# Second convolution: TensorE adds the own products and forms trace minus determinant in PSUM; VectorE writes the scaled logits in place

### What is the reference?

```python
forget_gate = jax.nn.sigmoid(x_ri @ Wf + bf + 2.0)
input_gate = jax.nn.sigmoid(x_ri @ Wi + bi)
delta = jax.nn.softplus(x_ri @ Wd + bd) * 0.1
...
Bx_r = Br * x_r - Bi_ * x_i
Bx_i = Br * x_i + Bi_ * x_r
inp_r = delta[..., :c] * input_gate[..., :c] * Bx_r
inp_i = delta[..., c:] * input_gate[..., c:] * Bx_i
...
Ah_r = Ar * h_r - Ai * h_i
Ah_i = Ar * h_i + Ai * h_r
return ((fg_r * Ah_r + inp_r, fg_i * Ah_i + inp_i), None)      # 16 times
...
logits = jnp.einsum('bsd,ed->bse', x, gate_w) + gate_b         # x: tokens, layer-normalized
probs = jax.nn.softmax(logits, axis=1)
vals, idx = jax.lax.top_k(probs.transpose(0, 2, 1), K)
```

### What was edited?

TensorE now forms two sums in PSUM, by multiplying float32 tiles with the identity or with a new negated identity and accumulating. The first, `complex_sum`, adds the four products `m_` into the bank `big`, in place of two VectorE instructions; it stands between the second and the third gate product. The second makes trace minus determinant in the bank half `beta`, in place of one VectorE instruction; it stands at the head of TensorE's step, and ScalarE takes the logarithm from there. `gf` now goes to SBUF, and `V2` to PSUM. The first two gate products wait for the semaphore `grown` in place of `soft`. VectorE writes the scaled logits straight into `logits`, which drops ScalarE's copy; the router's bias is added to the eight kept values at the end.

```diff
@@ -186,14 +187,15 @@
         taken[0] = rows_end
         gl = [carve(3, K, C) for _ in range(2)]
         bx = [carve(K, C) for _ in range(2)]
-        mu, ua = carve(K, C), carve(K, C)
+        gf, ua = carve(K, C), carve(K, C)
         m_, n_ = ([carve(K, CH) for _ in range(4)] for _ in range(2))
         tr, de = ([carve(K, CH) for _ in range(2)] for _ in range(2))
-        d2, d4, d8, V2, V4, V8, inv, y_, a0 = (carve(K, CH) for _ in range(9))
+        d2, d4, d8, V4, V8, inv, y_, a0 = (carve(K, CH) for _ in range(8))
+        V2 = bank[:, 6, K * C // 2:].rearrange("p (k c) -> p k c", k=K)
         big = psR.rearrange("p (k c) -> p k c", k=K)
         quad = psQ.rearrange("p (k c) -> p k c", k=K)
         pw, beta = (psCo[:, i * K * CH:(i + 1) * K * CH].rearrange("p (k c) -> p k c", k=K) for i in range(2))
-        rstd_e, scaled = carve(G * P // 2), carve(G * P // 2)
+        rstd_e = carve(G * P // 2)
         tsqT = tsq.rearrange("p k c -> p (k c)")
 
 
...
@@ -296,8 +298,8 @@
             return v.unsqueeze(2).broadcast_to([P, K, n])
 
 
-        V_OPS = ("m0", "u", "V2", "D", "p4", "V4", "p8", "V8", "p16", "x", "y", "nb", "b", "a0", "a", "ua", "gf",
-                 "mu_r", "mu_i", "hb", "h")
+        V_OPS = ("m0", "u", "V2", "p4", "V4", "p8", "V8", "p16", "x", "y", "nb", "b", "a0", "gf", "a", "ua",
+                 "hb", "h")
         AHEAD = ("m1", "m2", "m3", "m4", "bx_r", "bx_i", "s", "ff", "t", "d")
         OWN = ("p1", "p2", "p3", "p4")
 
...
@@ -904,12 +906,20 @@
 
             experts(0)
 
+            def complex_sum(products, done):
+                for half, w, v, first in ((re, negated, 1, True), (re, ident, 0, False), (im, ident, 2, True), (im, ident, 3, False)):
+                    mm = nc.tensor.matmul(big[:, :, half], w[:, :], products[v], start=first, stop=not first)
+                mm.then_inc(s[done], 1)
+
             def gates(st, k):
                 m, g = st.slot(k), 2 * NG + st.group(k)
                 pe.wait_ge(s["xT"], g + 1)
-                if st.on(k - 1):
-                    pe.wait_ge(s["soft"], st.group(k))
                 for w in range(3):
+                    if st.on(k - 1):
+                        pe.wait_ge(s["soft" if w == 2 else "grown"], st.group(k))
+                    if w == 2 and st.on():
+                        pe.wait_ge(s["own_did"], own_did(st, "p4"))
+                        complex_sum(m_, "mu_ps")
                     o = bank[:, GATES + w, :]
                     nc.tensor.matmul(o.rearrange("p (g q) -> p g q", g=G), ones16[:, :],
                                      bgtrio[:, w, :, :].rearrange("p b c -> p (b c)").unsqueeze(1).broadcast_to([PARTS, G, P]),
...
@@ -920,6 +930,12 @@
                 mm.then_inc(s["gates_ps"], 1)
 
             def conv1(st):
+                if st.on():
+                    if st.on(-1):
+                        pe.wait_ge(s["vector_did"], v_did(st, "ua", -1))
+                    pe.wait_ge(s["ahead_did"], ahead_did(st, "d"))
+                    nc.tensor.matmul(beta, ident[:, :], tr[st.slot()], start=True, stop=False)
+                    nc.tensor.matmul(beta, negated[:, :], de[st.slot()], start=False, stop=True).then_inc(s["det_ps"], 1)
                 if st.on(-1):
                     m, g = st.slot(-1), st.group(-1)
                     pe.wait_ge(s["rows_new"], NG + g + 1)
...
@@ -934,7 +950,7 @@
                 if st.on(-1):
                     pe.wait_ge(s["tT"], NG + g + 1)
                     if st.on(-2):
-                        pe.wait_ge(s["scaled"], g)
+                        pe.wait_ge(s["logits"], NG + g)
                     nc.tensor.matmul(psV, centred[:, :], tT.rearrange("p g i -> p (g i)"), start=True, stop=True)\
                         .then_inc(s["centred_ps"], 1)
                     pe.wait_ge(s["tsqT"], g + 1)
...
@@ -947,6 +963,9 @@
                     mm.then_inc(s["logits_ps"], 1)
                 if st.on(2):
                     gates(st, 2)
+                elif st.on():
+                    pe.wait_ge(s["own_did"], own_did(st, "p4"))
+                    complex_sum(m_, "mu_ps")
 
             pe.wait_ge(s["negated"], 1)
             pe.wait_ge(s["bias"], 3 * PARTS)
...
@@ -994,13 +1013,12 @@
                     act.wait_ge(s["logits_ps"], g)
                 nc.scalar.activation(tT.rearrange("p g i -> p (g i)"), psX, ACT.Identity).then_inc(s["tT"], 1)
 
-            def copy_logits(st, k, t):
-                g = (t - 1) * NG + st.group(k)
-                act.wait_ge(s["logits_ps" if t == 1 else "scaled"], g + 1 if t == 1 else st.group(k) + 1)
+            def copy_logits(st, k):
+                act.wait_ge(s["logits_ps"], st.group(k) + 1)
                 act.wait_ge(s["late_in"], 16 * LATE)
                 to = logits[:, :].rearrange("p (i j) -> p j i", j=N)[:, bass.ds(G * st.group(k), G), :]
-                nc.scalar.activation(to, (psS[1][:, 0:G * P // 2] if t == 1 else scaled).rearrange("p (g i) -> p g i", g=G), ACT.Identity,
-                                     bias=gbcol[:, t - 1:t]).then_inc(s["logits"], 1)
+                nc.scalar.activation(to, psS[1][:, 0:G * P // 2].rearrange("p (g i) -> p g i", g=G), ACT.Identity,
+                                     bias=gbcol[:, 0:1]).then_inc(s["logits"], 1)
 
             def copy_y(st, k, t):
                 m, g = st.slot(k), t * NG + st.group(k)
...
@@ -1235,10 +1254,8 @@
                 if st.on(2):
                     rstd(st, 2, 2, INPUT)
                 if st.on():
-                    act.wait_ge(s["vector_did"], v_did(st, "V2"))
+                    act.wait_ge(s["vector_did"], v_did(st, "p4"))
                     square(quad, V2)
-                    act.wait_ge(s["vector_did"], v_did(st, "D"))
-                    nc.scalar.activation(inv, inv, ACT.Ln, bias=2.0, scale=-2.0).then_inc(s["lnd"], 1)
                     act.wait_ge(s["lnd"], st.group() + 1)
                     nc.scalar.activation(inv, inv, ACT.Exp, scale=-1.0).then_inc(s["inv"], 1)
                 if st.on(-1):
...
@@ -1269,13 +1286,11 @@
                     nc.scalar.activation(gl[m], gl[m], ACT.Ln, bias=1.0).then_inc(s["logged"], 1)
                     act.wait_ge(s["logged"], st.group(1) + 1)
                     nc.scalar.activation(gl[m][:, 0:2, :, :], gl[m][:, 0:2, :, :], ACT.Exp, scale=-1.0).then_inc(s["gates"], 1)
-                if st.on(-2):
-                    copy_logits(st, -2, 2)
                 if st.on(-1):
                     g = st.group(-1)
                     act.wait_ge(s["logits_ps"], NG + g + 1)
                     if st.on(-2):
-                        act.wait_ge(s["scaled"], g)
+                        act.wait_ge(s["logits"], NG + g)
                     nc.scalar.activation(rstd_e, psV[:, G * P // 2:], ACT.Ln, bias=EPS_T).then_inc(s["ln_e"], 1)
                     act.wait_ge(s["ln_e"], g + 1)
                     nc.scalar.activation(rstd_e, rstd_e, ACT.Exp, scale=-0.5).then_inc(s["rstd_e"], 1)
...
@@ -1290,6 +1305,8 @@
                     m = st.slot(1)
                     square(quad, tr[m])
                     square(d2, de[m])
+                    act.wait_ge(s["det_ps"], st.group(1) + 1)
+                    nc.scalar.activation(inv, beta, ACT.Ln, bias=2.0, scale=-2.0).then_inc(s["lnd"], 1)
                     act.wait_ge(s["squared"], sq_did(st, "d2", 1))
                     square(d4, d2)
                     act.wait_ge(s["squared"], sq_did(st, "d4", 1))
...
@@ -1475,6 +1492,10 @@
                 dve.wait_ge(s["cand"], PIECES * (f + 1))
                 did(V.max(top, cand))
                 after("top")
+                if f == 0:
+                    did(V.tensor_copy(pack[:, 0:TOP], top))
+                else:
+                    did(V.tensor_scalar(pack[:, 0:TOP], top, gbcol[:, 1:2], None, ALU.add))
                 did(V.tensor_scalar(nmax, top[:, 0:1], -1.0, None, ALU.mult))
                 did(V.max_index(top_at, top, logits[:, :]))
                 after("top_at")
...
@@ -1599,22 +1620,23 @@
                     squared("t2")
                     dve.wait_ge(s["ahead_did"], ahead_did(st, "d"))
                     stt(V2, d_, -2.0, quad, ALU.mult, ALU.add)
-                    tt(inv, t_, d_, ALU.subtract)
                     after("V2")
+                    dve.wait_ge(s["lnd"], st.group() + 1)
                     tt(pw, t_, V2, ALU.mult)
                 if st.on(3):
                     sums(st, 3, 2, INPUT)
                 if st.on():
                     squared("V2q")
                     stt(V4, d2, -2.0, quad, ALU.mult, ALU.add)
-                    after("V4")
-                    tt(pw, pw, V4, ALU.mult)
                 if st.on(-2):
                     g = st.group(-2)
                     dve.wait_ge(s["rstd_e"], g + 1)
-                    dve.wait_ge(s["logits"], NG + g)
-                    V.tensor_tensor(scaled, psV[:, 0:G * P // 2], rstd_e, ALU.mult).then_inc(s["scaled"], 1)
-                if st.on():
```

(26 more changed lines are left out.)

### What does the profiler show before the change?

One profiled execution on the slowest core, in us unless ns is written; L12 is line 12 of the kernel. 1 busy time (PEld: TensorE's weight loads), 2 busy tenths in 40 slices (PEclk: granted clock), 3 DMA queues, 4 the chain that ended last, 5 costly groups with the idle time before them and its releaser, 6 DMA issues.

```text
span 1353.5 us, 23988 instructions
## 1 busy us (share of the span) xinstructions
PE 1046.1 (77%) x6235; PEld 800.7 (59%) x6297; DVE 1013.8 (75%) x1723; ACT 917.4 (68%) x1752; POOL 746.6 (55%) x835
## 2 busy tenths in 40 slices
PE   5999999987998898888866516677668677876634
PEld 4888888876777777777754314444445444544412
DVE  3766666763777777677654566999999999999993
ACT  4666666642788888788876665777776777777640
POOL 4333333322465545555440347887888788788701
PEclk9999999986999989899976656766766767667657
DMA  3222222222344334343338012222222222227400
GB/s 78 49 59 61 62 62 62 62 48 62 71 101 91 89 84 91 80 93 78 72 78 126 5 29 46 47 50 59 54 47 54 62 47 48 62 53 126 78 16 8
DMA packets 331059, 86.28 MB, mean 64 GB/s; under 512 B 325978, under 2 KB 330632, under 8 KB 331016
## 3 DMA queue, kind: packets, MB, share of 16 engines
q1 hardware_dynamic: 329784, 85.13, 29.3%
q0 software_dynamic: 512, 0.53, 0.2%
q10 hardware_dynamic: 720, 0.12, 0.0%
HBM read 60.30 MB, written 25.43 MB: 63 GB/s over the span
## 4 chain that ended last, share of the span: by engine, by line
PE 46%; ACT 18%; DVE 15%; issue 11%; POOL 6%; DMA 2%; ACTq 1%; DVEq 0%; POOLq 0%; SPq 0%
PE bank L749 9%; PE bank L728 8%; PE bank L919 7%; DVE bank L1581 4%; PE bank L695 3%; ACT L1106 3%; ACT L1105 3%; PE bank L738 3%; DVE zone L1584 3%; PE bank L659 3%; PE bank L714 3%; PE bank L705 2%; PE bank L914 2%; DVE bank L1584 2%; ACT logits L1002 1%
## 5 line engine op out<-in xcount | busy, mean ns | idle before, releaser
L524 POOL TENSOR_TENSOR zone<-zone 128x512 f32<-128x512 f32 x128 | 136.3, 1065 | 187.4 <-ACT zone L977 180.7
L534 POOL TENSOR_TENSOR zone<-zone 128x512 f32<-128x512 f32 x64 | 81.2, 1269 | 187.6 <-DVE zone L1409 187.6
L517 POOL TENSOR_TENSOR zone<-zone 128x512 f32<-128x512 f32 x128 | 140.5, 1097 | 78.6 <-DVE zone L1374 69.5
L919 PE MATMUL bank<-Wgblk,zone 128*128 128x128 f32 x768 | 178.5, 405 | 0.0
L919 PEld LDWEIGHTS bank<-Wgblk,zone 128*128 128x128 f32 x768 | 154.0, 298 | 37.1 <-issue 37.1
L728 PE MATMUL bank<-zone 64*128 64x128 f32 x1024 | 150.3, 288 | 12.1 <-issue 6.9
L728 PEld LDWEIGHTS bank<-zone 64*128 64x128 f32 x1024 | 125.6, 190 | 37.6 <-issue 37.6
L749 PE MATMUL bank<-zone 128*128 128x64 f32 x1024 | 131.6, 285 | 10.3 <-ACT zone L1030 10.3
L749 PEld LDWEIGHTS bank<-zone 128*128 128x128 f32 x1024 | 129.2, 205 | 11.4 <-ACT zone L1030 11.3
L1386 DVE TENSOR_REDUCE zone<-zone 128x8 f32<-128x512 f32 x128 | 86.9, 679 | 51.4 <-ACT zone L967 51.2
L967 ACT ACTIVATE zone<-zone 128x512 f32<-128x512 f32 x128 | 80.2, 627 | 61.0 <-POOL zone L517 60.9
(11 more groups left out here) (215 smaller groups left out, 2597.1 us busy)
## 6 DMA issues: line engine op xcount, KB each, us to landing
zone<-in_x SPq DMA_DIRECT2D x192, 128.0 KB, 2.4
zone<-x_d SPq DMA_DIRECT2D x128, 128.0 KB, 2.4
head_d<-zone SPq DMA_DIRECT2D x64, 128.0 KB, 2.0
zone<-head_d SPq DMA_DIRECT2D x64, 128.0 KB, 2.5
x_d<-zone SPq DMA_DIRECT2D x64, 128.0 KB, 2.1
out<-zone SPq DMA_DIRECT2D x64, 128.0 KB, 2.1
zone<-in_L_ffn_weight SPq DMA_DIRECT2D x8, 512.0 KB, 10.3
A<-in_L_ffn_weight SPq DMA_DIRECT2D x4, 512.0 KB, 6.6
```

Of the source, the lines that this page charges most:

```text
L517: nc.gpsimd.tensor_tensor(flat(r.dst[m]), flat(r.src[m]), across(r.stats[m][:, 1, :]), ALU.subtract)\
L524: nc.gpsimd.tensor_tensor(flat(r.dst[m]), flat(r.dst[m]), across(r.stats[m][:, 4, :]), ALU.mult)\
L919: mm = nc.tensor.matmul(o[:, c], xT[m][:, c], Wgblk[:, w, :], start=False, stop=i == G - 1)
```

### How long did it take before?

| | |
|---|---|
| median of 3 runs | 1355.89 us |
| profiled execution | 1355.33 us, span 1353.5 us |
| TensorE busy (matmul) | 1046.1 us, 77% |
| VectorE busy | 1013.8 us, 75% |
| ScalarE busy | 917.4 us, 68% |
| GpSimd busy | 746.6 us, 55% |
| mean granted TensorE clock | 0.824 of full |

### What happened to the run time?

Run time went up by 7.5%.

The changed kernel took 1460.16 us (median of four runs, 1456.45 to 1467.3); beside it the kernel before took 1358.76 us. The ratio is 1.075, with a 95% interval of 1.0692 to 1.0808.

The account below looks back on a forecast made before the run. The prediction took a serial loop through TensorE's program order as the bound: 10.2 + 6.5 = 17 us at full clock, 22 at low, some 18.8 us expected. Thirty steps of 3.8 us more: 1356 + 114 = 1470 us, range 1400 to 1530.

Parts of the forecast that it names:

- VectorE alone sets the pace before: Second convolution, kernel before: VectorE, busy 188.8 of 200 us, was said to set the step of 15.0 us.
- TensorE does not close the loop: Second convolution, kernel before: TensorE was said to have idle time and not to link one step to the next.
- 1.9 us a step are saved: VectorE: three small sums leave, 2.2 us a step; strided logits write gives 0.3 back; about 55 us in 30 steps.
- The new loop: Second convolution, changed kernel: addition pair to sum in series through TensorE's order, 17 us at full clock, 22 at low.
- The sum itself: TensorE's four new 256-column matmuls: twice the columns of one gate product, so 2.3 us or 4.1 at the low clock.
- The clock: TensorE's granted clock in the second convolution: expected to go from 0.69 to about 0.78 with 3.5 us more full-clock work.
- Trace minus determinant as a plain gain of 0.4 us: Stretch from addition pair to logits, 10.6 us: removing this small VectorE subtraction was said to take 0.4 us off.
- The way to the other side: ScalarE's square and TensorE's gate products run earlier, VectorE decides: 13.5 us a step, 1310 us; faster by over 1% given 0.07.

### Why was the prediction right, and which of its steps were not?

The main cause: the change put the sum of the own products behind two gate products in TensorE's program order, and these behind logits that wait for VectorE's and ScalarE's work of the same step. VectorE then waited 6.1 us a step for it. With trace minus determinant on VectorE in both, a kernel in which only the order differs, the sum ahead of the three gate products in place of between the second and the third, took 1354.6 us in place of 1484.8; the kernel before took 1356.8 and 1356.3 us beside them. In the changed kernel itself the same move gave 1392.9 us in place of 1460.2.

In the kernel before TensorE had a part in the loop too. From 860 to 1280 us the chain that ended last passes through the three gate products, which wait there for VectorE's line 1643, in 14 of some 29 steps:

```profile
1014.32 0.69 DVE zone L1643
...
1015.67 2.01 PE bank L919 x8
...
1018.21 2.00 PE bank L919 x8
...
1020.75 2.00 PE bank L919 x8
```

- **The time.** Predicted 1470 us (1400 to 1530), measured 1460.2. The step grew from 14.69 to 18.12 us, where 15.0 and 18.8 were forecast: 3.4 in place of 3.8 us.
- **VectorE alone sets the pace before, TensorE does not close the loop, and 1.9 us a step are saved.** Right in part. VectorE was busy 394.9 of 420 us, so 13.8 us of a step, and 267.6 of 420 after, 11.5 us of a step: the saving of 2.3 us was real and worth nothing. That TensorE stood outside the loop was wrong: the chain above goes through its gate products in about half of the steps.
- **The new loop: addition pair, V8, ScalarE's exponential and square, logits, two gate products, sum.** Right from ScalarE's exponential on; the way there was another. ScalarE never waited for V8 from 860 to 1280 us. It waited for VectorE's product p4 (29.9 us in 23 steps) and, behind that and a copy of its own, for TensorE's transposes of the next group (17.6 us in 23 steps); the chain passes through those in every step. The size came out all the same, as the stretch was read as a whole from the kernel before: the logits began 10.24 us after the pair (1006.36 to 1016.60), forecast 10.2. In this step, at the low clock, they took 1.98 us, forecast 2.2, and the two gate products with their bias 5.08 us (1018.58 to 1023.66), forecast 5.1.
- **The sum itself, 2.3 or 4.1 us.** This term was over-sized. In the chain of the changed kernel it took 1.74 us in most steps, at the high clock, and up to 2.71 us where the clock rose on the way; wholly at the low clock, in the kernel with the sum ahead of the centring, it took 3.78 us. It had been scaled by columns from the gate products, with 128 columns in a matmul where the sum has 256. A slip of addition goes the same way: the terms at the high clock make 6.3 us and not 6.5, so 16.5 and not 17.
- **The clock, about 0.78.** It was 0.74 in that stretch. A lower clock than forecast and a smaller sum partly cancelled, which is luck.
- **Trace minus determinant as a plain gain of 0.4 us.** Here the prediction missed a second loop. With the own sum back on VectorE alone the kernel took 1421.5 us, with both back 1367.7: by itself this sum on TensorE costs 54 us, since it puts 2.1 us of matmuls (at the low clock) and a logarithm between GpSimd's trace and ScalarE's squares of the next step. While the first loop is longer it is hidden, and moving it back alone even cost 25 us (1484.8 against 1460.2). The missed loop therefore did not show in the total.
- **The way to the other side, 1310 us if the sums are there in time.** It was the wrong number. With the sum ahead of the gate products and trace minus determinant on VectorE, VectorE's wait shrank to 1.4 us a step, and the time was 1354.6 us. VectorE was busy for only 83% of a step of 14.73 us, as long as the old one of 14.69: in most steps a loop through ScalarE and GpSimd decides, and in every fourth the one through the sum.
- **Load as the cause** is out for this change: with equal TensorE work two kernels took 1354.6 and 1484.8 us by the place of the sum, and the clock that came with it. The place ahead of the centring did not help (1462.8 us), as it delayed the square that ScalarE takes ahead of its gate logarithm.

The trace shows each matmul group at its place in the program, however long its inputs had been ready: the products were done at 1014.1 and the sum began at 1023.66. The Trainium skill ("PSUM — Partial Sum Buffer", section "Engine vs sequencer instructions") says that the queues of ScalarE, VectorE and GpSimd are strict FIFO, and that TensorE's matmuls start and complete in program order, while a weight load may overlap matmuls in flight. For the matmuls the trace agrees, by the 9.5 us between these two times.

Open stays the 0.7% that the rest of the change costs with both sums on VectorE (1367.7 us), 0.38 us a step: the strided write is 0.19 us longer by its duration (0.60 against 0.41 us), but nothing shows that it is part of this, and the rest was not isolated.

### What carries over to other kernels?

Work handed from the busiest engine to one with idle time costs nothing only if it stands in that engine's program where its inputs are just ready and its result is not yet needed; write down the whole loop from the result back to itself, with everything that stands ahead of the moved work in program order, before the saving is counted. Then look for the next loop: here three loops lay within 4 us of each other (mean steps of 18.1, 16.6 and 14.7 us where each decided most of them), so that taking 2.3 us off the busiest engine could gain nothing, and undoing one of two harmful moves told little alone. When a move on an engine misfires, try another place for it first; it was worth 130 us here, clock included.

### What did the hardware show that was not expected?

TensorE's granted clock did not follow its busy time. Over 860 to 1280 us the kernel before had 0.71 and the changed one 0.74, with TensorE busy 306 and 313 us. With trace minus determinant on VectorE, the kernel with the sum between the gate products had 0.73 with TensorE busy 278 us, and the one with the sum ahead of them 0.93 with 282 us.

Nor does the idle time just ahead of a group of matmuls tell its clock. The transposes of the next group in the kernel before (first fence) and in the one at 0.93 (second fence), with the idle time ahead of them in brackets:

```profile
1008.06 1.09 PE L659 MATMUL bank<-ident,zone 128*128 128x128 f32 x4 [3.41 <-ACT zone L995]
...
1024.39 1.09 PE L659 MATMUL bank<-ident,zone 128*128 128x128 f32 x4 [0.78 <-ACT zone L995]
```

```profile
982.21 0.63 PE L661 MATMUL bank<-ident,zone 128*128 128x128 f32 x4 [3.32 <-ACT zone L1005]
...
1011.80 0.63 PE L661 MATMUL bank<-ident,zone 128*128 128x128 f32 x4 [2.44 <-ACT zone L1005]
```

A duration of 1.09 us is the low level, 1.2 GHz, and 0.63 us the high one, 2.4 GHz. In the kernel before 10 of 28 such groups ran at the low level from 860 to 1280 us, one of them after 3.41 us of idle time and nine after 0.78 us, when TensorE had been at the low level already; in the other kernel all 28 ran at the high one, after 2.34 to 4.18 us of idle time. One of the eight matmul passes of a gate product took 348 ns on average with the sum between the gate products and 288 ns with it ahead of them. So the move came with a faster TensorE; how much of the 130 us is the clock's, and why it rose, is not shown.

The Trainium skill ("TensorE: Matmul & The Clock Gate", section "HAM oscillation — how this bites in real kernels") describes a kernel whose bursts of matmuls, parted by DMA waits, each begin at the low clock. The trace agrees for the kernel with the sum between the gate products and trace minus determinant on VectorE, where all 22 groups of transposes, after 4.04 to 4.66 us of idle time, took 1.02 to 1.09 us. It does not for the kernel at 0.93, where none of the 28 did.
